# Twelve more expert weight blocks converted to bf16 in DRAM, during the output products

### Which function is being tuned?

```python
# x: [4, 4096, 2048] f32; each core has 2048 tokens of its own
x = x + attn(layernorm(x), Wq, Wk, Wv, Wo, norm_w)     # gated linear attention, 16 heads of 128
x = x + ffn(layernorm(x), gate_w, w1, w2, w3, ws1, ws2, ws3)

def attn(x, ...):
    q = silu(x @ Wq.T); f = sigmoid(x @ Wk.T); log_f = log_sigmoid(f); v = x @ Wv.T
    o = chunked_gla(q, v, log_f)           # S_t = diag(f_t) S_{t-1} + outer(k_t, v_t); o_t = q_t @ S_t
    return rmsnorm(o, norm_w) @ Wo.T       # the output products

def ffn(x, ...):                           # 8 experts of width 1024, top 2, and one shared expert
    weights, idx = top_k(softmax(x @ gate_w.T), 2)
    h = einsum('td,eid->eti', x, w1)
    g = silu(h) * einsum('td,eid->eti', x, w3)
    eo = einsum('eti,edi->etd', g, w2)
    y = sum over the two experts of a token of weight * eo
    return y + silu(x @ ws1.T) * (x @ ws3.T) @ ws2.T
```

### Which lines change?

Twelve blocks more are copied into `wcb`: chunks 8 (a w1 block) and 17 (a w2 block) of experts 2 to 7. They are not issued among the attention heads but behind the scatters of tiles 0 to 11, one behind each, and count on a semaphore of their own, for which GpSimd waits before it loads chunk 72 (the first of the third block of the feed-forward part, expert 1). The `elif` that became `if` keeps the ring's own wait for chunk 72. `pool_chunk` finds the twelve blocks in `CPY` and reads them from `wcb` as bf16; the rest of the program is as before.

```diff
@@ -112,9 +112,12 @@
 for _e in range(NX):
     for _j in (1, 4, 7, 10, 13, 16, 19, 22) + MORE.get(_e, ()):
         CPY[_e, _j] = len(CPY)
-NCP = len(CPY)
 COPY0 = 5
 COPIES = [("wo", i) for i in range(16)] + sorted(CPY, key=CPY.get)
+COPIES2 = [(_e, _j) for _e in range(2, 8) for _j in (8, 17)]
+for _c in COPIES2:
+    CPY[_c] = len(CPY)
+NCP = len(CPY)
 COPY_AT = {g: [] for g in range(NG)}
 for _i, _c in enumerate(COPIES):
     COPY_AT[COPY0 + _i * (SLOT[2, 15] - COPY0) // len(COPIES)].append(_c)
@@ -296,6 +299,7 @@
         self.d_wq = [sem("d_wq%d" % i) for i in range(3)]
         self.d_wv = [[sem("d_wv%d_%d" % (i, j)) for j in range(2)] for i in range(2)]
         self.d_cp = sem("d_cp")
+        self.d_cp2 = sem("d_cp2")
         self.d_wo = [sem("d_wo%d" % i) for i in range(4)]
         self.d_xr = [sem("d_xr%d" % i) for i in range(2)]
         self.d_y1 = [sem("d_y1_%d" % i) for i in range(2)]
@@ -1577,7 +1581,9 @@
         elif c == 16:
             p.wait_ge(self.d_x2, 16 * 16)
             p.wait_ge(self.t_gate, 16)
-        elif c >= NRING:
+        elif c == 24 * 3:
+            p.wait_ge(self.d_cp2, 16 * len(COPIES2))
+        if c >= NRING:
             o, i = (c - NRING) // 24, (c - NRING) % 24
             if o == 0 and 2 <= i < 6:
                 p.wait_ge(self.t_wo, 64)
@@ -1629,6 +1635,9 @@
             self.pool_chunk(p, c)
         for n in range(14):
             self.pool_scatter(p, n)
+            if n < len(COPIES2):
+                e, j = COPIES2[n]
+                p.dma_start(self.wcb[CPY[e, j], :, :], self.w_block(e, j)).then_inc(self.d_cp2, 16)
         for c in range(6, 14):
             self.pool_chunk(p, c)
         for c in range(17, 23):
```

### Where does the old version spend its time?

How to read it: one execution, slowest core, us unless ns; L and a number is a source line. 1 busy time by engine, 2 the same in 40 slices (tenths; PEclk the granted TensorE clock), 3 DMA queues, 4 the chain that set the end, 5 groups by cost and what they waited for, 6 DMA issues and landing times.

```text
span 2227.6 us, 44667 instructions; the slowest of 8 cores (2216.6 to 2227.6 us)
## 1 busy us (share of the span) xinstructions
PE 2155.9 (97%) x15860; PEld 1382.8 (62%) x16021; DVE 1053.0 (47%) x2109; ACT 692.1 (31%) x1353; POOL 303.0 (14%) x495
## 2 busy tenths in 40 slices
PE   6899999999999998999999999999999999999999
PEld 4666566666666655554445679677686786744444
DVE  6775666666666675666762221221211212124456
ACT  4776444445445454311122021221211212110000
POOL 2000101011110010011113102111111011122210
PEclk9999999999999999999999999999999999999999
DMA  9999999997989996577769999799898989966556
GB/s 151 195 179 203 172 120 122 111 124 99 120 105 119 116 109 114 210 246 246 240 230 292 295 230 220 183 220 250 192 224 207 221 191 228 235 218 219 168 182 236
DMA packets 95414, 419.97 MB, mean 189 GB/s; under 512 B 12160, under 2 KB 16272, under 8 KB 84240
## 3 DMA queue, kind: packets, MB, share of 16 engines
q0 software_dynamic: 57312, 255.40, 64.2%
q1 hardware_dynamic: 37872, 161.50, 21.9%
HBM read 468.79 MB, written 165.68 MB: 285 GB/s over the span
## 4 chain that ended last, share of the span: by engine, by line
PE 91%; issue 3%; DVE 2%; ACT 2%; DMA 1%; DVEq 0%; POOL 0%; ACTq 0%; SPq 0%; POOLq 0%
PE ps L764 20%; PE ps L818 15%; PE ps L480 11%; PE ps L450 10%; PE ps L775 10%; PE ps L499 9%; PE ps L461 9%; ACT xg L1095 1%; PE ps L584 1%; DVE FW L1139 1%; PE ps L561 1%; DMA xp<-x_own 1%; PE ps L598 1%; PE ps L596 1%; PE ps L572 1%
## 5 line engine op out<-in xcount | busy, mean ns | idle before, releaser
L1085 ACT ACTIVATE sil<-ps 128x384 bf16<-128x384 f32 (+2 forms) x160 | 75.0, 469 | 565.5 <-PE ps L764 419.0
L764 PE MATMUL ps<-xg,wr 128*128 128x256 bf16 x2048 | 245.8, 273 | 0.9 <-issue 0.8
L775 PE MATMUL ps<-xg,wr 128*128 128x0 bf16 x2048 | 245.3, 273 | 0.0
L1428 DVE TENSOR_TENSOR gb<-sil,ps 128x256 bf16<-128x256 bf16 (+1 forms) x128 | 62.4, 487 | 381.8 <-PE ps L764 296.5
L461 PE MATMUL ps<-xT,wq 128*128 128x512 bf16 x974 | 234.1, 380 | 5.2 <-DVE qt L1214 2.0
L480 PE MATMUL ps<-wv,xT 128*128 128x256 bf16 (+1 forms) x2304 | 235.9, 261 | 0.9 <-ACT xT L876 0.9
L450 PE MATMUL ps<-xT,wk 128*128 128x512 bf16 x989 | 223.9, 379 | 2.8 <-issue 0.4
L818 PE MATMUL ps<-wr,gb 128*128 128x512 bf16 x1000 | 219.7, 379 | 7.1 <-ACT xg L1095 2.4
L499 PE MATMUL ps<-wo,ob 128*128 128x512 bf16 x994 | 223.9, 379 | 2.5 <-DVE scb L1177 0.9
L480 PEld LDWEIGHTS ps<-wv,xT 128*128 128x128 bf16 x2304 | 202.4, 98 | 22.9 <-issue 1.2
L764 PEld LDWEIGHTS ps<-xg,wr 128*128 128x128 bf16 x2048 | 200.0, 98 | 25.5 <-issue 1.4
(11 more groups left out here) (160 smaller groups left out, 2570.6 us busy)
## 6 DMA issues: line engine op xcount, KB each, us to landing
wr<-wcb POOLq DMA_DIRECT2D x124, 512.0 KB, 19.0
wr<-w_t POOLq DMA_DIRECT2D x116, 512.0 KB, 26.2
wcb<-w_t POOLq DMA_DIRECT2D x100, 512.0 KB, 22.2
xs<-zt SPq DMA_DIRECT2D x40, 512.0 KB, 24.7
xst<-xs SPq DMA_DIRECT2D x40, 512.0 KB, 25.7
y1d<-y SPq DMA_DIRECT2D x18, 1024.0 KB, 17.6
y<-x_own SPq DMA_DIRECT2D x16, 1024.0 KB, 6.9
eo<-eos SPq DMA_DIRECT2D x32, 512.0 KB, 4.6
```

Of the source, the lines that this page charges most:

```text
L764: ins = t.matmul(self.ps[:, bk, 0:w], self.chunk(c)[:, k * 128:(k + 1) * 128], rhs, start=(k == 0), stop=(k == 15))
L775: ins = t.matmul(self.ps[:, bk, 0:CAP - 256].shape_from_register(cols), self.wr[c % NRING][:, k * 128:(k + 1) * 128], self.xg[(b - 1) % 2] ...
L1085: a.activation(self.sil[n % 2][:, 0:w], self.ps[:, self.bank[0, b, ic, s], 0:w], AF.Silu).then_inc(self.a_sil, 1)
L1428: v.tensor_tensor(dst, self.sil[n % 2][:, 0:w], self.ps[:, self.bank[1, b, ic, s], 0:w], OP.mult).then_inc(self.v_g, 1)
```

### What were the times without the change?

| | us |
|---|---|
| time, median of 3 | 2231.31 (2230.91 to 2236.47) |
| the profiled execution's own time | 2229.15 |
| its span, slowest core (6) | 2227.6 |
| spans of the eight cores | 2216.6 to 2227.6 |
| granted TensorE clock, mean by core | 0.996 to 0.999 |
| TensorE busy | 2155.9 (97%) |
| VectorE, ScalarE, GpSimd busy | 1053.0, 692.1, 303.0 |

### What was predicted before the run?

TensorE was taken to bound the kernel before and after the change. From 2231.3 us, 1 us was taken off for lighter ring loads and 0 added for the copies, giving a forecast of 2230 us, range 2223 to 2236.

### Faster or slower?

Change in run time: +1.7%.

The changed kernel is slower: a ratio of 1.0169 to the kernel before (95% interval 1.0151 to 1.0186), with a median of 2271.23 us against 2233.89 us. The prediction was 2230 us, within a range of 2223 to 2236 us. The profiled execution took 2272.16 us, and its slowest core, again core 6, spans 2270.6 us. Every core is longer, 2245.1 to 2270.6 us. (One slip in the description of the change: chunk 72 is the first of the fourth block of the feed-forward part, which is expert 2.)

The account below looks back on a forecast made before the run.

Parts of the forecast that it names:

- Twelve lighter ring loads win 0 to 3 us: Experts: 12 of 240 ring loads get lighter; gain 0 to 3 us, taken as 1 us.
- A copy is 3 to 5 us of all DMA engines: Output products: each 0.5 MB copy takes 3 to 5 us, raising load from 11 to 14 or 16 us per 15.
- The copy delays the store of one tile and the load of the next: Output products: the delayed load takes 6.8 us, TensorE has no wait on it, PSUM banks stand between; cost 0.
- Load on average against room on average: Output products: DMA about 0.73 busy; copies raise the load from 11 to 14 or 16 us in each 15 us.
- The copies' issue on GpSimd is free: Output products: GpSimd idles 12.30 us between scatters, so issuing 0.6 us more costs nothing.
- The way to the other side: Output products: residual tiles 1 us later than banks hold, in 12 tiles, give 2243 us; slower by over 0.3%: 0.10.

### Why was the prediction wrong?

The prediction was no change, 2230 us; the kernel became 1.69% slower. The main cause: in the output products the twelve copies share the DMA engines with SyncE's store of the single transposed tile `x2T`. The reuse of that buffer moved from 9.3 to 14.9 us behind the store's issue, where TensorE's gate product had 0.6 us to spare; and once, in the longest wait, the store was issued 8.4 us later, because SyncE first had to wait for a residual store that was held up as well. So TensorE waited 27.7 us instead of 0.4 us and its 1024 output matmuls ran at a mean of 393 ns instead of 379 (14.3 us). The stretch from the first to the fourteenth scatter grew by 40.0 us. With the same copies, but with the store of `x2T` issued ahead of the residual load, the ratio fell from 1.0169 to 1.0052.

1. *Twelve lighter ring loads win 0 to 3 us, as TensorE waits for no weight load on the slowest core.* Right. With the lighter reads and no copies the ratio was 0.9995 (0.9983 to 1.0006). A DMA share of 0.91 in the experts looked like a limit, and the waits said that it was none.

2. *A copy is 3 to 5 us of all DMA engines, so the load rises from 11 to 14 or 16 us of each 15.* Right in size. With the store of `x2T` issued first, the DMA share from 1010 to 1160 us was 1.00 with all twelve copies, nine of them in this stretch, and 0.79 with six copies, four of them in it, against 0.69 before. An estimate from these shares is 5.2 us and 3.8 us for each copy.

3. *The copy delays the store of one tile and the load of the next, but that costs nothing, as the load lands in 6.8 us and TensorE has no wait on it.* This is the step that failed. It followed the copy's effect only through the residual tile `y`, which has two buffers and PSUM banks behind it, and passed over the third transfer that SyncE issues in each tile, the store of `x2T`, which the copy delays on its way and which also goes out late when SyncE has to wait for the residual store. Its row stood in the waits of before: ScalarE waited 48.4 us in 9 tiles for `x2d<-x2T`. The wait cost nothing then, because ScalarE is not the engine that sets the time, but it says that the buffer comes free later than ScalarE wants it. The two numbers that mattered were, in one tile, when ScalarE ended (1056.67 + 1.93 = 1058.60 us) and when TensorE asked (1059.18 us). "TensorE has no wait" was read as slack; it was 0.6 us of slack there and at most 1.1 us in the other tiles from 1010 to 1160 us, and in one of them TensorE already waited 0.4 us.

4. *Load on average against room on average.* With six copies the DMA share was 0.72 from 1010 to 1160 us, against 0.69 before, and the time still 1.41% longer. What counts is which transfer is in flight when the copy starts: in four of the five tiles in which TensorE waited with all twelve copies, the copy came 0.3 us behind the store of `x2T`.

5. *The copies' issue on GpSimd is free, with 12.30 us idle between scatters.* Right: after the change GpSimd still idled at least 11.17 us before each of the fourteen pairs of scatters, waiting for VectorE's indices.

6. *The way to the other side: residual tiles late by more than the banks hold, in all twelve tiles, 2243 us.* Late residual tiles did occur, but not as the main cause. In the changed kernel VectorE waited for a residual load only twice, 7.4 us in all, and TensorE never for that reason. With all twelve copies and the store of `x2T` issued first, VectorE waited 38.5 us for residual loads in ten tiles, the DMA share was 1.00, and the time was 2245.22 us; that this is near 2243 us is in part luck, as TensorE's waits named there were again those for `x2T`, 5.8 us. No term of the sum held the clock, and the slower matmuls were a third of the loss.

TensorE's clock deserves a word. After a wait in which TensorE did 0.62 us of work in 10 us, the granted clock was 0.50 for about 4 us. The Trainium skill, "TensorE: Matmul & The Clock Gate", section "HAM oscillation — how this bites in real kernels", tells of such a pattern, matmuls between DMA waits that start again at the lower clock each time; the trace agrees, with 27.7 us of waits and 14.3 us more in the matmuls behind them.

Why only every second tile has a wait is read from the trace and was not tried. In the tiles between, SyncE waited 10.2 to 11.7 us for the residual store, so that the store of `x2T` went out 4.9 to 6.4 us behind the copy instead of 0.3 us ahead of it; and TensorE, delayed by its wait and at the lower clock, came later, so that ScalarE was released by TensorE and not by the store. Not settled either: a second buffer for `x2T` was not tried, and what twelve copies still cost with the store issued first (0.52%) has no cause shown beyond its coming with a DMA share of 1.00.

### What carries over to other kernels?

Before background transfers are put into a stage, list every transfer that goes out in one round of it, also those whose wait ends on an idle engine, and for each take the time at which its buffer comes free and the time at which the next user asks. Where the two are within a microsecond, a wait of zero on the main engine is no slack, and a mean DMA share of 0.72 protected nothing here. For each transfer look also at what its queue waits for just before it, as a wait there makes it late before it has begun. The cheapest help may be the order in which one queue issues: with the tight store first, six copies of 0.5 MB were free that had cost 1.4%. With all twelve copies that store did not land sooner in the new order, it only started sooner, and 70% of their cost was gone.

### What did the runs show of the hardware?

A DMA issued by GpSimd from DRAM to DRAM, 0.5 MB written as bf16 from f32, takes some 3.8 to 5.2 us of all DMA engines here, an estimate from the DMA shares with and without copies (0.79 and 1.00 against 0.69). It adds 5.6 us to a 0.5 MB store issued 0.3 us ahead of it on another queue (9.3 to 14.9 us to the reuse of the store's buffer). Being issued first did not protect the store. The wait for a 1 MB store issued 8.4 to 8.5 us behind such a copy was 7.6 to 8.5 us where no second copy followed, and 10.2 to 11.7 us where one did, against 3.5 to 5.4 us with no copies. The granted clock stayed at 0.97 to 1.00 with the DMA engines at a share of 1.00; the stretches at 0.50 that were looked at in the output products came behind waits of TensorE of 9.5 and 4.9 us.
